# A graph network on one core: three attention phases run as one, and the second norm's affine step on VectorE

## What was changed

The three attention phases become one: an item passes through all of them in one of five SBUF slots and is stored once, after the third. Each phase has its own banks and buffers now (banks 0 to 4 for phase 0, bank 5 and 6 to 7 shared by phases 1 and 2), most of them single. The apply of phases 1 and 2 moves from VectorE to ScalarE. The layers' banks are renumbered, the rows of weights arrive in two DMAs, and the mask has three buffers. In the layers the second norm's apply, scale and bias are eight VectorE passes. The order tables are new.

```diff
-START = (-12.81, 357.13, 528.13, 757.98, 1168.58, 1577.50)
-PERIOD = (22.15, 10.60, 12.01, 25.67, 25.77, 25.50)
+START = (0.00, 0.00, 0.00, 686.46, 1091.16, 1484.32)
+PERIOD = (37.42, 37.42, 37.42, 25.30, 25.62, 26.35)
...
-    xs = [nc.dram_tensor(f"xs{n}", x.shape, F32, kind="Internal").ap() for n in range(5)]
+    xs = [nc.dram_tensor(f"xs{n}", x.shape, F32, kind="Internal").ap() for n in range(L)]
...
+        fslots = [ur[1], xr[0], xr[1], xr[2], ur[0]]
...
         def l1_vector(dve, i):
...
-                dve.wait_ge(*l1["h1_sb"].at(i, h + 1))
-                dve.scalar_tensor_tensor(out=uh, in0=uh, scalar=0.2, in1=uh, op0=ALU.mult, op1=ALU.max).then_inc(l1["leak"].sem, 1)
-                dve.wait_ge(*l1["leak"].at(i, h + 1))
-                dve.tensor_tensor(uh, uh, x_slot(1, i)[:, 2 * h:2 * h + 2, :], ALU.add).then_inc(l1["u"].sem, 1)
+                dve.wait_ge(*l1["relu"].at(i, h + 1))
+                dve.scalar_tensor_tensor(out=u[:, 2 * h:2 * h + 2, :], in0=bank[:, 6 + h, :].rearrange("p (t d) -> p t d", t=2), scalar=0.2,
+                                         in1=u[:, 2 * h:2 * h + 2, :], op0=ALU.mult, op1=ALU.add).then_inc(l1["t"].sem, 1)
...
-            dve_apply(dve, n1, i, u, u)
+            dve_shift(dve, n1, i)
...
         def l2_tensor(pe, i):
...
-                    pe.wait_ge(*x_at(2, i))
+                    pe.wait_ge(*n1.z.at(i, TT))
+                    pe.wait_ge(*(l1["xt_lo"].at(i + 1, 2) if i < G - 1 else a2["pt_sb"].at(i - 1, 1)))
...
+                    pe.wait_ge(*(l1["wh_sb"].at(i + 1, 2) if i < G - 1 else l2["ex"].at(i - 1, 4)))
...
         def ly_scalar(act, i, l):
...
-            yield from act_apply(act, nf, n, u2, u2)
...
         def ly_vector(dve, i, l):
...
-            dve_shift(dve, nf, n)
+            for h in range(2):
+                yield
+                if h == 0:
+                    dve.wait_ge(*n1.root.at(G + n, 1))
+                for t in (2 * h, 2 * h + 1):
+                    dve.scalar_tensor_tensor(out=u2[:, t, :], in0=u2[:, t, :], scalar=n1.mv[:, t, 0:1], in1=row[:, RL * l + R_G2, :],
+                                             op0=ALU.subtract, op1=ALU.mult).then_inc(n1.z.sem, 1)
+            for h in range(2):
+                yield
+                for t in (2 * h, 2 * h + 1):
+                    dve.wait_ge(*n1.z.at(G + n, t + 1))
+                    dve.scalar_tensor_tensor(out=u2[:, t, :], in0=u2[:, t, :], scalar=n1.rstd[n % 2][:, t:t + 1], in1=row[:, RL * l + R_B2, :],
+                                             op0=ALU.mult, op1=ALU.add).then_inc(ly["aff"].sem, 1)
...
         def ly_gpsimd(pool, i, l):
...
-            pool.wait_ge(*nf.z.at(n, TT))
-            pool.tensor_tensor(u2, u2, rows4(R_G2 + l), ALU.mult).then_inc(ly["aff"].sem, 1)
-            yield
-            pool.wait_ge(*ly["aff"].at(n, 1))
-            pool.tensor_tensor(u2, u2, rows4(R_B2 + l), ALU.add).then_inc(ly["aff"].sem, 1)
```

More of the change, by code:

```diff
@@ L40 @@
 WQ, WK, WV, WO, W2T, W2M = range(6)
-R_WI, R_WJ, R_G1, R_B1, R_G2, R_B2 = 0, L, 2 * L, 3 * L, 4 * L, 5 * L
-ROWS = 6 * L
+R_WI, R_WJ, R_G1, R_B1, R_G2, R_B2 = range(6)
+RL = 6
+ROWS = RL * L
 LAG = 2
@@ L83 @@
     "scalar": (
[L84 to L91, removed]
[8 rows of a table added]
     ),
     "vector": (
[8 rows of a table removed]
[8 rows of a table added]
     ),
     "gpsimd": (
[L104 to L109, removed]
+        (7.26, 40.23, 65.32),
+        (86.91, 101.39),
+        (138.79, 149.01),
+        (-35.01, 38.66, 55.43, 61.17, 93.02),
+        (-3.11, 64.26, 82.11, 87.07, 114.41),
+        (132.25,),
     ),
     "sync": (
[L112 to L117, removed]
+        (-15.97, -3.74, 38.20),
+        (),
+        (157.77,),
+        (-34.90, -27.05, 28.16, 100.77),
+        (-13.77, -11.92, 47.99, 95.77),
+        (153.17,),
     ),
@@ L187, in gnn_kernel @@
         adjf = sb("adjf", [P, TT, N])
-        negm = [sb(f"negm{n}", [P, TT, N], F32R) for n in range(2)]
+        negm = [sb(f"negm{n}", [P, TT, N], F32R) for n in range(3)]
         mbd = [sb(f"mbd{n}", [P, TT, P], F32R) for n in range(2)]
@@ L198, in gnn_kernel @@
         ssj = sb("ssj", [P, TT])
-        emx = sb("emx", [P, TT])
-        esm = sb("esm", [P, TT])
+        emx, emx1, emx2 = (sb(f"emx{n}", [P, TT]) for n in range(3))
+        esm1, esm2 = (sb(f"esm{n}", [P, TT]) for n in (1, 2))
+        esm = [sb(f"esmy{n}", [P, TT]) for n in range(2)]
         class Norm:
@@ L233, in gnn_kernel @@
+        a2, at = (signals(name, e_ps=1, e_add=1, e_max=1, e_sub=1, e_exp=1, e_sum=1, e_inv=1, pt_ps=1, pt_sb=1, agg_ps=1) for name in ("a2", "at"))
+        n0, n1, n2 = (Norm(n) for n in ("n0", "n1", "n2"))
         x_in = [sem(f"x_in{n}") for n in range(3)]
         adj_in = [sem(f"adj_in{n}") for n in range(2)]
-        st_u = [sem(f"st_u{n}") for n in range(2)]
+        f_in = [sem(f"f_in{n}") for n in range(5)]
+        f_st = [sem(f"f_st{n}") for n in range(5)]
         st_2 = [sem(f"st_2{n}") for n in range(2)]
@@ L256, in gnn_kernel @@
         val_sw = v4(5).rearrange("p (t d) -> p t d", t=TT)
[L257 to L262, removed]
+        xth1, xtl1, xth2, xtl2 = (f[:, 1, k, :].rearrange("p (k r) -> p k r", k=KC) for k in range(KC) for f in (f1_h, f1_l))
+        late = lambda n: row[:, RL + 4 * n:RL + 4 * n + 4, :].rearrange("p t d -> p (t d)")
+        h_t, ha_t = (late(n).rearrange("p (c r) -> p c r", c=KC) for n in range(2))
+        val2 = late(2).rearrange("p (q b d) -> p q b d", q=2, b=2)
+        ry = late(2).rearrange("p (t d) -> p t d", t=TT)
+        ey = u2b[:, :, :]
+        wh = junk[:, :, :]
         x2 = v4(5).rearrange("p (q b d) -> p q b d", q=2, b=2)
@@ L278, in split3, with xf, xf_at, stored_f @@
             return pe.matmul(out_ap, ll, rh, start=False, stop=last, skip_group_check=True)
[L280 to L289, removed]
+        fslots = [ur[1], xr[0], xr[1], xr[2], ur[0]]
+        def xf(i):
+            return fslots[i % 5]
+        def xf_at(i):
+            return f_in[i % 5], 16 * (i // 5 + 1)
+        def stored_f(i):
+            return f_st[i % 5], 16 * (i // 5 + 1)
+        def x_at(n):
+            return x_in[n % 3], 16 * (n // 3 + 1)
+        def x_slot(n):
+            return xr[n % 3]
+        def adj_at(q):
             return adj_in[q % 2], 16 * (q // 2 + 1)
-        def stored(ph, i):
-            return st_u[i % 2], 16 * ((ph * G + i) // 2 + 1)
         def stored2(n):
             return st_2[n % 2], 16 * (n // 2 + 1)
[L299 to L308, removed]
         def adj_done(q):
[L311 to L314, removed]
+            return l1["mask"].at(q, 2) if q < G else ly["adjf"].at(q - G, 1)
         units = [("small", 0), ("small", 1), ("mix", 3), ("small", 2)] + [("ffb", l, k) for l in range(L) for k in range(KC)]
@@ L383, in prep_scalar @@
                 elif unit[0] == "w1":
-                    if unit[1] == 2 and unit[2] == 0:
-                        act.wait_ge(*ly["used"].at(G - 1, FC))
+                    if unit[1] and unit[2] == 0:
+                        act.wait_ge(*(ly["used"].at(G - 1, FC) if unit[1] == 2 else l2["u"].at(G - 1, 1)))
                     if u == N_PREP:
@@ L457, in rows_vector @@
             dve.wait_ge(r_in, 32)
-            dve.tensor_tensor(row[:, R_B1:R_B1 + L, :], row[:, R_B1:R_B1 + L, :], b2_rows, ALU.add).then_inc(r_in, 1)
+            dve.tensor_tensor(row[:, R_B1, :], row[:, R_B1, :], b2_rows[:, 0, :], ALU.add).then_inc(r_in, 1)
+            for l in range(1, L):
+                if l == 1:
+                    yield
+                    dve.wait_ge(r_late, 16)
+                b1 = row[:, RL * l + R_B1, :]
+                dve.tensor_tensor(b1, b1, b2_rows[:, l, :], ALU.add).then_inc(r_late, 1)
         def prep_tensor(pe):
@@ L553, in l0_tensor @@
         def l0_tensor(pe, i):
-            yield
-            pe.wait_ge(*x_at(0, i))
-            if i == 0:
-                pe.wait_ge(made, 1)
-            else:
-                pe.wait_ge(*l0["k_sb"].at(i - 1, 2))
-            for k in range(KC):
-                pe_xt(pe, x_slot(0, i), 6 + k, k).then_inc(l0["xt_ps"].sem, 1)
-            yield
-            pe.wait_ge(*l0["xt_lo"].at(i, 2))
-            if i == 0:
-                pe.wait_ge(w_lo, 1)
-            def cols(w, b):
-                for o in range(KC):
-                    for k in range(KC):
-                        ins = split3(pe, bank[:, b + o, :], ws_h[:, w, k, o * P:(o + 1) * P], ws_l[:, w, k, o * P:(o + 1) * P],
-                                     xth[0][:, k, :], xtl[0][:, k, :], k == 0, k == KC - 1)
-                return ins
@@ L584, in l0_tensor, with cols, rows_ @@
-            cols(WK, 6).then_inc(l0["k_ps"].sem, 1)
+            def cols(w, o):
+                for k in range(KC):
+                    ins = split3(pe, bank[:, 4, :], ws_h[:, w, k, o * P:(o + 1) * P], ws_l[:, w, k, o * P:(o + 1) * P],
+                                 xth[0][:, k, :], xtl[0][:, k, :], k == 0, k == KC - 1)
+                return ins
```

(164 more changed lines are left out.)

567 lines of the change are left out of this document (247 added, 320 removed), and 34 rows, old and new, of the table DUE.

## The computation

```python
x = ln(x + relu(mha8(x, adj; Wq, Wk, Wv)) @ Wo)              # phase 0, 8 heads
Wh = x @ W1g; e = leaky(Wh@a1 [i] + Wh@a2 [j])               # phase 1
x = ln(x + leaky(softmax(masked e, axis=1) @ Wh))
h = x @ W.T + b; s = (h @ attn) @ h.T                        # phase 2
x = ln(x + elu(softmax(masked s) @ h)); x3 = x
for l in range(3):                                            # three layers
    a = softmax(masked leaky(x@wi [i] + x@wj [j] + b))
    h = ln(x + a @ x) * g1[l] + beta1[l]
    x = ln(h + gelu(h @ W1[l] + b1[l]) @ W2[l] + b2[l]) * g2[l] + beta2[l]
out = ln(x3 + x)
```

## Where the time went without the edit

| what | before |
|---|---|
| median of 3 runs | 2087.05 us (2081.67 to 2089.55) |
| profiled execution, its own time | 2083.57 us |
| its span in the trace | 2081.6 us |
| TensorE matmul busy | 1888.0 us (91%) |
| VectorE busy | 1543.4 us (74%) |
| ScalarE busy | 1264.8 us (61%) |
| GpSimd busy | 894.4 us (43%) |
| mean granted TensorE clock | 0.951 |
| moved by DMA | 172.50 MB, 83 GB/s |

### One profiled run, no edit

The page is one execution under the profiler, slowest core; times in us unless marked ns, Lnnn a source line. Parts: engine busy times, 40 slices in busy tenths (PEclk is TensorE's granted clock), DMA queues, the critical chain, the costliest instruction groups (busy, mean ns, idle before and its releaser), DMA issues.

```text
span 2081.6 us, 42462 instructions
## 1 busy us (share of the span) xinstructions
PE 1888.0 (91%) x16304; PEld 1630.6 (78%) x16304; DVE 1543.4 (74%) x4278; ACT 1264.8 (61%) x2191; POOL 894.4 (43%) x633
## 2 busy tenths in 40 slices
PE   6898989867779994999999999999999999999995
PEld 5777777656667772888888888888888788888885
DVE  1566767779997777777777777777777788888874
ACT  1345454533236663677777677777777677777774
POOL 0001100022334544355555555555555566665654
PEclk7899999998789996999999999999999999999998
DMA  4222222323333333122222222222212223333321
GB/s 144 80 75 83 78 68 75 98 84 108 125 101 117 120 115 111 47 67 67 66 67 72 74 92 82 86 68 67 67 54 67 76 57 87 87 87 87 87 64 59
DMA packets 198505, 172.50 MB, mean 83 GB/s; under 512 B 58144, under 2 KB 194336, under 8 KB 198176
## 3 DMA queue, kind: packets, MB, share of 16 engines
q1 hardware_dynamic: 198304, 169.79, 27.8%
HBM read 111.04 MB, written 50.33 MB: 78 GB/s over the span
## 4 chain that ended last, share of the span: by engine, by line
PE 49%; ACT 4%; DVE 3%; DMA 2%; SPq 1%; issue 1%; POOL 0%; POOLq 0%; ACTq 0%; DVEq 0%
PE bank L276 15%; PE bank L278 14%; PE bank L277 14%; PE bank L948 2%; PE bank L503 2%; DMA out<-big 1%; DMA out<-u2b 1%; ACT ws_h L1198 1%; ACT bank L1191 1%; PE bank L1125 1%; SPq L1332 1%; ACT ur L544 1%; DVE ws_l L1266 1%; DVE nf_stat L517 1%; ACT u2b L544 0%
## 5 line engine op out<-in xcount | busy, mean ns | idle before, releaser
L276 PE MATMUL bank<-f_h,ws_h 128*128 128x256 f32 x1536 | 438.9, 286 | 0.4 <-DVE ws_l L1266 0.4
L278 PE MATMUL bank<-f_h,ws_l 128*128 128x256 f32 x1536 | 428.5, 279 | 0.0
L277 PE MATMUL bank<-f_l,ws_h 128*128 128x256 f32 x1536 | 428.0, 279 | 0.0
L1266 DVE TENSOR_TENSOR ws_l<-bank,ws_h 128x512 fp32r<-128x512 f32 x384 | 263.7, 687 | 216.1 <-ACT ws_h L1198 215.2
L1191 ACT ACTIVATE bank<-bank,ffb 128x512 f32<-128x512 f32 x384 | 253.1, 659 | 257.7 <-PE bank L278 255.0
L276 PE MATMUL bank<-xt_h,f_h 128*128 128x512 f32 x768 | 317.7, 414 | 6.6 <-DVE ws_l L1266 4.2
L277 PE MATMUL bank<-xt_l,f_h 128*128 128x512 f32 x768 | 302.9, 394 | 0.0
L278 PE MATMUL bank<-xt_h,f_l 128*128 128x512 f32 x768 | 301.8, 393 | 0.0
L276 PEld LDWEIGHTS bank<-f_h,ws_h 128*128 128x128 f32 x1536 | 288.1, 188 | 13.3 <-DVE ws_l L1266 0.8
L277 PEld LDWEIGHTS bank<-f_l,ws_h 128*128 128x128 f32 x1536 | 288.7, 188 | 12.0
L278 PEld LDWEIGHTS bank<-f_h,ws_l 128*128 128x128 f32 x1536 | 288.2, 188 | 0.0
(11 more groups left out here) (189 smaller groups left out, 4461.0 us busy)
## 6 DMA issues: line engine op xcount, KB each, us to landing
xr<-xs SPq DMA_DIRECT2D x80, 512.0 KB, 5.0
xs<-ur SPq DMA_DIRECT2D x48, 512.0 KB, 4.5
big<-xs SPq DMA_DIRECT2D x192, 128.0 KB, 2.9
adji<-adj_in SPq DMA_DIRECT2D x96, 128.0 KB, 4.8
stage<-w SPq DMA_DIRECT2D x18, 512.0 KB, 4.9
xr<-x_in SPq DMA_DIRECT2D x16, 512.0 KB, 4.0
big<-big SPq DMA_DIRECT2D x32, 256.0 KB, 3.7
xs<-big SPq DMA_DIRECT2D x16, 512.0 KB, 4.1
```

The lines of the kernel that those rows point to most:

```text
L276: pe.matmul(out_ap, lh, rh, start=first and start, stop=False, skip_group_check=True)
L277: pe.matmul(out_ap, lh, rl, start=False, stop=False, skip_group_check=True)
L278: return pe.matmul(out_ap, ll, rh, start=False, stop=last, skip_group_check=True)
L1266: dve.tensor_tensor(gl[:, m % GSLOTS, :], bank[:, f % 2, :], f32(gh[:, m % GSLOTS, :]), ALU.subtract).then_inc(ly["g_lo"].sem, 1)
```

## Measured

New time over old: 0.9541, so faster.

| what | before | after |
|---|---|---|
| median | 2084.36 us (2080.66 to 2089.55, 4 runs) | 1989.05 us (1988.27 to 1990.21, 4 runs) |
| span in the trace | 2081.6 us | 1988.4 us |
| TensorE matmul busy | 1888.0 us | 1847.8 us (93%) |
| VectorE busy | 1543.4 us | 1609.4 us (81%) |
| ScalarE busy | 1264.8 us | 1246.7 us (63%) |

The ratio is 0.9541, 95% interval 0.9517 to 0.9566: 95 us faster. (The runs of before beside this comparison are not all those of the table ahead of the prediction, so the medians differ a little.)

A forecast was written before the change was run, and what follows sets the result against it. TensorE was taken to set the time from 850 us on, with idle time and a lower clock before that. About 90 us gained ahead of the layers, less 15 charged in them, net 75: 2012 us, 8 in 10 between 1960 and 2058.

The forecast's parts named there:

- the clock's term: Ahead of the layers, where the granted clock was 0.91 and 0.88: a better clock saves some 15 us.
- 15 us were charged: In the last layer, VectorE at about 400 of 420 us delays the splits that TensorE waits for: 15 us lost.
- the idle term: First 850 us: TensorE stands idle about 162 us; merging the phases lets half return, leaving about 85.
- the turn at 850: Turn from the attention phases to the layers, once a 12.9 us wait: stays, while those at 400 and 590 vanish.
- VectorE would not be the limit of the merged phases: Ahead of the layers: VectorE has 612 us of work, part goes to ScalarE, so neither engine becomes the limit.
- 3.4 forecast: Second norm in the layers: eight VectorE passes of 409 to 474 ns each, about 3.4 us an item.
- the shorter end: End behind the layers, with the second norm's ScalarE and GpSimd passes gone: given no gain.

## Review

### Why the prediction was right

**The outcome and its main cause.** The forecast was 2012 us (1960 to 2058) against 2087, and the kernel took 1989.05 us, 0.9541 of before. The main cause is the merge of the three attention phases, with what belongs to it (their own banks and buffers, and passes of phases 1 and 2 moved off VectorE): with the second norm put back as it was, and the layers in their old order, the kernel still took 1997.7 us, ratio 0.9596. The first gelu of the layers came at 754.5 us there, at 753.4 in the changed kernel and at 836.3 before.

**Where TensorE's time came from.** The prediction let half of the 162 us of idle time return (77 us) and gave 15 us to the clock, about 90 together. The sum was near (82.9 us in the trace), but the terms were not. For the same matmuls (8025 and 8026) the idle time fell only by 50 us, from 160 to 110, where 77 were forecast, and the busy time fell by 33 us, from 669.9 to 637.0, where the clock's term was 15. That the two errors, 27 us too much and 18 too little, nearly cancel is luck. The total was 75 us forecast and 95 measured, and most of that difference lies in the layers and the end, where 15 us were charged and 10 gained. The granted clock was 0.84 in a stretch of phase 1 where TensorE was busy 85 of 120 us, and it is 0.99 from 60 to 640 us after the change, with TensorE busy 92%. The Trainium skill, in "TensorE: Matmul & The Clock Gate", Part 1, says that the gate grants one of two clocks by how busy TensorE has been recently; the trace agrees, since the dense mix held the full clock (2.4 GHz) almost throughout, and the thin phase 1 fell back to the half (1.2 GHz) again and again, as in these 12 us of it:

```profile
488.00:492.00 4.00, 1.91 (x8) 1.35 (x8) 3.93 (x9) 2.91 (x5) 2.07 (x2) 1.00 0.00 1
492.00:496.00 4.00, 2.23 (x13) 1.82 (x14) 3.93 (x8) 1.20 (x2) 0.00 (x0) 0.70 0.06 6
496.00:500.00 4.00, 4.00 (x21) 4.00 (x21) 3.83 (x16) 0.42 (x1) 1.28 (x2) 0.50 0.88 285
```

TensorE was busy 1.91 and 2.23 us of 4 there before the clock was at 0.50, and at 0.50 it was busy all of the time with 21 matmuls.

**What the idle term missed.** One recurring pass in each phase, from its first to its fifteenth repeat, gives the pace of the items. Before, the add that ends phase 0 runs from 79.8 to 429.4 us, the leaky pass of phase 1 from 443.4 to 623.7, the last pass of phase 2 from 639.2 to 807.1. That is 697.8 us for 15 steps, or 46.5 us an item for all three. After, the last pass of phase 2 runs from 161.0 to 733.8 us, 572.8 us, 38.2 an item. (The first two passes come twice an item, so the 46.5 is too high by about 0.2.) The pace gives 125 us. But what is left of the time to the first gelu grew from 138.5 to 180.6 us, and took 42 back: the longer pipeline is slower to fill and to empty. In the drain, from 640 to 747 us, TensorE is idle 45 us; before, it was idle 29 us from 790 to 850. The prediction said that the turn at 850 stays, and did not see that it grows.

**That VectorE would not be the limit of the merged phases** held: it was busy 444.6 of 580 us. The passes taken off it had a part in that. VectorE's work ahead of the layers fell from 596.7 to 522.1 us; an estimate from these rows is that, with those 75 us left on it, it would have been busy some 89% of the merged stretch. No kernel was run with the phases merged and these passes left on VectorE.

**The strongest rival in hindsight, relief of VectorE, is open in part.** It was 94% busy in phase 1 before, with 34 us of TensorE's waits in 120 us for its passes, and the change also moves and drops passes of it there. With only the normalising passes moved to ScalarE and the phases apart, the kernel took 2127.6 us, with the leaky step lightened as well 2124.7, and with the moved passes later in the queue 2162.7, against 2081 before. VectorE fell from 113 to 95, 83 and 103 of 120 us in phase 1, and TensorE did 458 matmuls in that time before, then 453, 441 and 474. So in the last of the three phase 1 went faster, 172.8 us in place of 180.3 between the first and the last leaky pass, and its loss lies in phase 2 (249.3 us for 167.9), where TensorE waited for reloaded items (28.2 us from 620 to 780). Relief of VectorE with the phases apart thus gave no gain as a whole, but it did speed phase 1 in one order, so VectorE's load held that phase in part. Since the positions were set by hand it stays open what a fitted order would have gained from it.

**How the merge does it** is not shown in full. With the same instructions, buffers and traffic, but phase 0 and phases 1 and 2 in separate blocks of the queues, the kernel took 2278.6 us, all of the loss ahead of the layers, with TensorE busy 69% at a clock of 0.87. With blocks half as long it took 2351.4 us. So the gain hangs on the interleaving, and less traffic and missing turns don't secure it. That it works because dense phase 0 fills the waits of the thin phases fits the traces, but the block runs don't separate this from chains that a bad order delays: if the mix alone counted, the shorter blocks should have lost less, and they lost more. Traffic was not tested alone; before, TensorE's waits for loaded items were 0.7 and 0.4 us in phases 1 and 2, beside one of 7.1 us at the very start that stays (7.4 after), which speaks against it.

**The second norm's eight VectorE passes.** They measured 477 and 478 ns, 3.8 us an item for 3.4 forecast. The prediction charged 15 us for them in the last layer, where VectorE would be at 95%. That step failed: VectorE was busy 191.1 of 200 us from 1553 to 1753 us, as dense as forecast, and TensorE 195.9, against 195.0 in the same part of before. From first to last gelu the layers took 6.5 us less, not 15 more. In the kernel before, the norm alone took 2078.9 us, ratio 0.9989 (0.9976 to 1.0001), and in the changed kernel its share, with its order, is the step from 0.9596 to 0.9541, some 11 us (8 in the traces). Nothing was given for the shorter end; it is 21.7 us behind the last gelu in place of 25.5.

### What to carry to other kernels

Where phases that each leave the matrix engine idle can run through one pipeline, count three terms: the pace of an item (46.5 to 38.2 us here), the clock that the denser stretch holds (33 us here, more than twice what was allowed for it), and the fill and drain of a deeper pipeline, which took back a third of the pace's gain.

Do not judge half of a change by undoing it inside an order fitted to the whole: with the same passes the kernel took 2084 us when they were placed by hand and 1998 us with their own order tables. The same holds for a rival tested with passes set by hand: of two places for the same moved passes, one made phase 1 slower (188.5 us) and one faster (172.8). A component counts only once its kernel has an order that was made for it, and the row of the critical engine's waits shows whether it has (67.4 against 3.4 us for the same wait).

A second engine's busy share does not tell whether it slows the first; the first one's waits do. VectorE at 95% left TensorE busy 195.9 of 200 us in the last layer, and at 94% it went with 34 us of TensorE's waits in 120 us of phase 1.

### What the runs showed that was not expected

- The place of instructions in in-order queues was worth more than the instructions. Six passes an item set by hand into an order fitted to others cost 87 us (2084.4 against 1997.7), and four weight splittings shifted by 27 us or less on VectorE cost 14.5 us (2093.4 against 2078.9), with one wait of TensorE of 6.2 us.
- The clock dips even in the full layers: before, it was 0.98 from 1636 to 1836 us. All of the dip lies from 1640 to 1660 us (0.87 and 0.79 in its two halves), and so does the one long wait of TensorE in its layers, 4.0 us. After the change it was 1.00 from 1553 to 1753 us, and the longest wait there is 1.8 us.
- The same passes taken off an engine at 94% changed the pace of its phase either way, by where they went in the other engine's queue (458 matmuls in 120 us before, then 453 and 474).
